# Even experts' weights in the relation products' buffer, with expert 0's loaded during the first gather

**Trace summary.** The page is one execution under the profiler, slowest core; times in us unless marked ns, Lnnn a source line. Parts: engine busy times, 40 slices in busy tenths (PEclk is TensorE's granted clock), DMA queues, the critical chain, the costliest instruction groups (busy, mean ns, idle before and its releaser), DMA issues. The chain is left out here.

```text
span 4487.9 us, 59668 instructions
## 1 busy us (share of the span) xinstructions
PE 3434.5 (77%) x18753; PEld 2624.6 (58%) x18753; DVE 1900.5 (42%) x5881; ACT 912.2 (20%) x2407; POOL 1689.3 (38%) x1769
## 2 busy tenths in 40 slices
PE   7999999455666666667999644556666788999996
PEld 3444444344555555665666444445555567999996
DVE  4555300123334444453555421223343445544687
ACT  2333333000000111112333200000000002444554
POOL 1000000566666666652222366666666660000000
PEclk9999999677767767777999877777888889999998
DMA  4333443333444445543333323333444454444333
GB/s 147 153 152 148 151 171 158 119 104 112 120 124 135 135 136 148 154 141 119 113 116 114 105 84 90 109 115 117 126 138 139 149 157 146 153 125 118 109 109 114
DMA packets 246926, 580.34 MB, mean 129 GB/s; under 512 B 45059, under 2 KB 130588, under 8 KB 232783
## 3 DMA queue, kind: packets, MB, share of 16 engines
q1 hardware_dynamic: 157504, 332.35, 22.2%
q0 software_dynamic: 85344, 238.92, 18.4%
q10 hardware_dynamic: 3760, 5.24, 0.4%
HBM read 384.29 MB, written 191.42 MB: 128 GB/s over the span
## 5 line engine op out<-in xcount | busy, mean ns | idle before, releaser
L931 POOL DMA_INDIRECT a_msg<-scratch_hrel,k_rel_row x782 | 757.3, 968 | 441.1 <-issue 213.3
L1655 POOL DMA_INDIRECT b_msg<-scratch_gx,k_src_row x782 | 771.5, 987 | 400.1 <-issue 220.7
L1005 PE MATMUL a_ps<-a_hit,a_msg 128*128 128x128 f32 x3128 | 570.6, 346 | 241.5 <-issue 167.3
L717 PE MATMUL r_psm<-k_w,r_xnT 128*128 128x512 f32 x1568 | 694.1, 598 | 10.4 <-ACT r_hst L681 9.5
L1005 PEld LDWEIGHTS a_ps<-a_hit,a_msg 128*128 128x128 f32 x3128 | 510.5, 250 | 284.1 <-issue 193.6
L1706 PE MATMUL b_ps<-b_hit,b_msg 128*128 128x128 f32 x3128 | 488.6, 317 | 224.7 <-DVE b_hit L1797 116.5
L1706 PEld LDWEIGHTS b_ps<-b_hit,b_msg 128*128 128x128 f32 x3128 | 468.6, 231 | 272.0 <-issue 138.5
L2109 PE MATMUL l_psg<-k_hall,k_whhT 128*128 128x125 f32 x4640 | 550.5, 277 | 5.2 <-DVE k_hall L2235 5.2
L2109 PEld LDWEIGHTS l_psg<-k_hall,k_whhT 128*128 128x128 f32 x4640 | 538.2, 193 | 5.7 <-DVE k_hall L2235 5.7
L717 PEld LDWEIGHTS r_psm<-k_w,r_xnT 128*128 128x128 f32 x1568 | 293.4, 191 | 354.5 <-issue 341.0
L1810 DVE TENSOR_TENSOR k_accT<-k_accT,b_ps 128x256 f32 x196 | 82.6, 421 | 637.2 <-DMA a_typ<-scratch_typ 451.7
(11 more groups left out here) (285 smaller groups left out, 3765.3 us busy)
## 6 DMA issues: line engine op xcount, KB each, us to landing
scratch_hrel<-r_hst SPq DMA_DIRECT2D x98, 1024.0 KB
l_xr<-scratch_xrow SPq DMA_DIRECT2D x146, 512.0 KB
scratch_xrow<-n_xs SPq DMA_DIRECT2D x50, 512.0 KB
a_typ<-scratch_typ SPq DMA_DIRECT2D x196, 96.0 KB
a_msg<-scratch_hrel,k_rel_row POOLq DMA_INDIRECT x782
b_msg<-scratch_gx,k_src_row POOLq DMA_INDIRECT x782
n_xb<-scratch_gx SPq DMA_DIRECT2D x48, 256.0 KB
scratch_xtab<-g_xn SPq DMA_DIRECT2D x49, 132.0 KB
```

The source lines that it names most:

```text
L717: mm = pe.matmul(psm[:, c % 4], xnT[:, u, kk], k.w[:, kk, c * 512:(c + 1) * 512], start=(kk == 0), stop=(kk == 1))
L931: pool.indirect_dma_start(msg[:, q, j], None, table, bass.IndirectOffsetOnAxis(ap=rows_of[:, g, j:j + 1].bitcast(U32), axis=0)).then_inc(s ...
L1005: mm = pe.matmul(ps[:, u, kk, 0:WIN], msg[:, g % SL, j, kk * P:(kk + 1) * P], hit[:, u, j], start=(j == 0), stop=(j == pieces(g)[-1]))
L1655: pool.indirect_dma_start(msg[:, q, j], None, rows_of, bass.IndirectOffsetOnAxis(ap=k.src_row[:, g, j:j + 1].bitcast(U32), axis=0)).then_i ...
```

**Old kernel.**

| What | us |
|---|---|
| Median of 3 runs | 4452.94 (4443.76 to 4460.74) |
| The profiled execution's own time | 4489.64 |
| Span of the profiled execution | 4487.9 |
| First gather, first to last message gather issued | 803.9 to 1999.0 |
| Experts' stage, first weight load to first product | 2058.15 to 2079.38 |
| Last first-layer product of the experts begins | 2505.9 |

**Computes.**

```python
# x = x + relation layer
h_all = jnp.einsum('nd,rdo->rno', layernorm(x), W_r)          # 16 relations
msg = h_all[edge_type, src] / deg[edge_type, dst][:, None]
x = x + segment_sum(msg, dst, N) + layernorm(x) @ W0_w.T + W0_b

# x = x + experts: 8 experts, top 1, capacity C = ceil(1.25 * T / E) = 977
idx, prb = argmax(softmax(h @ gate_w + gate_b)), max(...)
buf = zeros((E, C, D)).at[idx, pos_safe].set(h, mode='drop')   # D = 256
hmid = relu(einsum('ecd,edf->ecf', buf, w1) + b1[:, None, :])  # F = 1024
ybuf = einsum('ecf,efd->ecd', hmid, w2) + b2[:, None, :]
x = x + nan_to_num(ybuf[idx, pos_g] * (prb * kept)[:, None])

# then a graph convolution over the same edges, and an LSTM scan
...
```

**Modification.** One buffer for two stages, an earlier load, products after four blocks.

One half of the relation products' staging buffer becomes a tile of its own, `slab`, which stays allocated for the stages behind it. In the experts' stage it holds the weights of experts 0, 2, 4 and 6; odd experts keep a buffer of that stage. Expert 0's two weight matrices (1 MB each) are loaded into it on the sync queue at the middle slot of the first gather. Expert 1's are issued by ScalarE after the eighth of expert 0's sixteen activations, instead of at the start. TensorE turns the biases first, then four blocks of expert 0, and turns the other four behind every second of the first eight products. In the first gather the stores of the summed rows count on a semaphore of their own, so a scaled row's buffer is free once its own store has landed.

```diff
@@ stage_relations
-        hst = sb("r_hst", [P, 2, R * D], F32)
+        hst = (k.slab, sb("r_hst", [P, R * D], F32))
...
+def slab_weights(k, queue, w1, w2):
+
+    F = w1.shape[2]
+    queue.dma_start(k.slab[:, 0:2 * F].rearrange("p (k f) -> p k f", k=2),
+                    w1[0].rearrange("(k p) f -> p k f", p=P)).then_inc(k.s_slab, 16)
+    queue.dma_start(k.slab[:, 2 * F:].rearrange("p (f d) -> p f d", d=k.D),
+                    w2[0].rearrange("(f p) d -> p f d", p=P)).then_inc(k.s_slab, 16)
@@ stage_first, sync
                     for g in slots:
                         if along and g + 2 < NG:
                             types(g + 2)
+                        if g == slots[len(slots) // 2]:
+                            slab_weights(k, sp, w1, w2)
...
-                            sp.dma_start(halves(k.xtab[1 + t * P:1 + (t + 1) * P, k.DB:k.XW]), x1(t)).then_inc(s_d[t % XR], 16)
-                            sp.dma_start(halves(k.gx[t * P:(t + 1) * P, D:2 * D]), x1(t)).then_inc(s_d[t % XR], 16)
+                            sp.dma_start(halves(k.xtab[1 + t * P:1 + (t + 1) * P, k.DB:k.XW]), x1(t)).then_inc(S["dx"], 16)
+                            sp.dma_start(halves(k.gx[t * P:(t + 1) * P, D:2 * D]), x1(t)).then_inc(S["dx"], 16)
...
+                    sp.wait_ge(k.s_slab, 32)
@@ stage_first, scalar
-                            act.wait_ge(s_d[t % XR], 48 * (t // XR))
+                            act.wait_ge(s_d[t % XR], 16 * (t // XR))
@@ stage_experts
-        w1s, w2s = sb("w1s", [P, 2, 2, F]), sb("w2s", [P, 2, FB, D])
+        w1s = (k.slab[:, 0:2 * F].rearrange("p (k f) -> p k f", k=2), sb("w1s", [P, 2, F]))
+        w2s = (k.slab[:, 2 * F:].rearrange("p (f d) -> p f d", d=D), sb("w2s", [P, FB, D]))
...
+            if e:
+                queue.dma_start(w1s[u][:, :, :], w1[e].rearrange("(k p) f -> p k f", p=P)).then_inc(s_w[u], 16)
+                queue.dma_start(w2s[u][:, :, :], w2[e].rearrange("(f p) d -> p f d", p=P)).then_inc(s_v[u], 16)
             queue.dma_start(b2s[:, u], b2[e:e + 1].rearrange("o d -> (o d)").partition_broadcast(P)).then_inc(s_c[u], 16)
@@ stage_experts, tensor
-                for n in range(TB):
-                    turn(0, n)
                 pe.wait_ge(S["b"], 16)
                 pe.transpose(psy[:, 0, 0:EX * FB], b1r[:], k.ident[0:EX * FB, 0:EX * FB]).then_inc(S["bt"], 1)
+                for n in range(TB // HB):
+                    turn(0, n)
                 pe.wait_ge(S["bc"], 1)
...
                         mm.then_inc(S["h"], 1)
-                    pe.wait_ge(s_v[u], 16 * (e // 2 + 1))
+                        if e == 0 and i % 2 and i < 2 * (TB - TB // HB):
+                            turn(0, TB // HB + i // 2)
+                    if e:
+                        pe.wait_ge(s_v[u], 16 * ((e + 1) // 2))
@@ stage_experts, scalar
                 weights(act, 0)
-                weights(act, 1)
...
+                        if e == 0 and i == FB:
+                            weights(act, 1)
```

More of the change, by code:

```diff
@@ L577, in store @@
                             sp.dma_start(k.hrel[bass.ds(t * P, P), h * HW:(h + 1) * HW],
-                                         hst[:, u, h * HW:(h + 1) * HW]).then_inc(s_h[u], 16)
+                                         hst[u][:, h * HW:(h + 1) * HW]).then_inc(s_h[u], 16)
                     prime(k, sp, (*s_h, *s_n))
@@ L680, in tile @@
                             rest(k, act, S["mm"], NC * t + c + 1)
-                            act.copy(hst[:, u, c * 512:(c + 1) * 512], psm[:, c % 4]).then_inc(S["ea"], 1)
+                            act.copy(hst[u][:, c * 512:(c + 1) * 512], psm[:, c % 4]).then_inc(S["ea"], 1)
                             if c == 5 and more >= 1:
@@ L743, in stage_relations, with stage_first @@
         for_windows(k, "deg", deg.window, ended, lambda: run(True), fresh=k.degT)
-def stage_first(k, x, W0_b, gate_w, gate_b, table, rows_of):
+def slab_weights(k, queue, w1, w2):
[4 more added lines that the diff above has]
+                    w2[0].rearrange("(f p) d -> p f d", p=P)).then_inc(k.s_slab, 16)
+def stage_first(k, x, W0_b, gate_w, gate_b, table, rows_of, w1, w2):
     nc, D, NG, NT, EX = k.nc, k.D, k.NG, k.NT, k.EX
@@ L766, in stage_first @@
     nm = ("tok", "ld", "x0", "x1", "x2", "x3", "tp", "a", "st", "var", "std", "rec", "nm", "xn", "t2", "xt", "lg",
-          "rt", "ex", "pe", "sl", "xw", "li", "la", "gd", "wr", "tr", "d0", "d1", "d2", "d3")
+          "rt", "ex", "pe", "sl", "xw", "li", "la", "gd", "wr", "tr", "dx", "d0", "d1", "d2", "d3")
     S = {n: k.sem("g_" + n) for n in nm}
@@ L771, in stage_first @@
     s_s = [k.sem(f"g_s{u}") for u in range(SR)]
+    k.s_slab = k.sem("g_slab")
     TB = k.CS // P
@@ L980, in _ @@
                     for u in range(XR):
-                        sp.wait_ge(s_d[u], 48 * len(range(u, NT, XR)))
+                        sp.wait_ge(s_d[u], 16 * len(range(u, NT, XR)))
+                    sp.wait_ge(S["dx"], 32 * NT)
                 @block.tensor
@@ L1326, in weights @@
             u = e % 2
-            queue.dma_start(w1s[:, u], w1[e].rearrange("(k p) f -> p k f", p=P)).then_inc(s_w[u], 16)
-            queue.dma_start(w2s[:, u], w2[e].rearrange("(f p) d -> p f d", p=P)).then_inc(s_v[u], 16)
+            if e:
+                queue.dma_start(w1s[u][:, :, :], w1[e].rearrange("(k p) f -> p k f", p=P)).then_inc(s_w[u], 16)
+                queue.dma_start(w2s[u][:, :, :], w2[e].rearrange("(f p) d -> p f d", p=P)).then_inc(s_v[u], 16)
             queue.dma_start(b2s[:, u], b2[e:e + 1].rearrange("o d -> (o d)").partition_broadcast(P)).then_inc(s_c[u], 16)
@@ L1357, in _ @@
                     u = e % 2
-                    pe.wait_ge(s_w[u], 16 * (e // 2 + 1))
+                    if e:
+                        pe.wait_ge(s_w[u], 16 * ((e + 1) // 2))
                     for i in range(FB * HB):
@@ L1367, in _ @@
                         for kk in range(2):
-                            mm = pe.matmul(psh[:, i % 4, 0:z - a], w1s[:, u, kk, f * P:(f + 1) * P], xT[:, u, kk, a:z],
+                            mm = pe.matmul(psh[:, i % 4, 0:z - a], w1s[u][:, kk, f * P:(f + 1) * P], xT[:, u, kk, a:z],
                                            start=(kk == 0), stop=(kk == 1))
                         mm.then_inc(S["h"], 1)
-                    pe.wait_ge(s_v[u], 16 * (e // 2 + 1))
+                        if e == 0 and i % 2 and i < 2 * (TB - TB // HB):
+                            turn(0, TB // HB + i // 2)
+                    if e:
+                        pe.wait_ge(s_v[u], 16 * ((e + 1) // 2))
                     for n in range(TB):
@@ L1379, in _ @@
                         for f in range(FB):
-                            mm = pe.matmul(psy[:, n % 2, 0:D], hT[:, f, n * P:(n + 1) * P], w2s[:, u, f],
+                            mm = pe.matmul(psy[:, n % 2, 0:D], hT[:, f, n * P:(n + 1) * P], w2s[u][:, f],
                                            start=(f == 0), stop=(f == FB - 1))
@@ L2351, in gnn_moe_gcn_lstm @@
                 k.base = es("base", [1, k.NG], I32)
+                k.slab = es("slab", [P, k.R * k.D])
                 k.win_i, k.win_f = es("win_i", [P, 1], I32), es("win_f", [P, 1])
@@ L2364, in gnn_moe_gcn_lstm @@
                     table = k.hrel.rearrange("n (r d) -> (n r) d", r=k.R)
-                    stage_first(k, x, L0_gnn_W0_b, L0_ffn_gate_w, L0_ffn_gate_b, table, k.rel_row)
+                    stage_first(k, x, L0_gnn_W0_b, L0_ffn_gate_w, L0_ffn_gate_b, table, k.rel_row, L0_ffn_w1, L0_ffn_w2)
                     k.end_stage()
```

**Estimate beforehand.** The prediction took the kernel, where the change acts, to be bound by a start-up the experts' products wait for, then by TensorE. It summed 11 - 2 - 2 = 7 us less, giving 4445 us, range 4431 to 4460.

**After the run.** About level: a run takes 0.17% less time than it did.

| | Before | After |
|---|---|---|
| Median of 20 runs, us | 4452.18 (4438.22 to 4460.74) | 4444.56 (4437.97 to 4451.98) |
| Ratio, 95% interval | | 0.9983 (0.9976 to 0.9990) |
| Profiled span, us | 4487.9 | 4443.8 |
| First token gather to first product | 2059.66 to 2079.38: 19.7 us | 2041.55 to 2050.85: 9.3 us |
| First token gather to last scatter's issue | 485.9 us | 475.3 us |

A forecast was written before the change was run, and what follows sets the result against it.

The forecast's parts named there:

- the start's gain: Start of the experts' stage: first product at about 2068 instead of 2079.38, from four blocks and weights moved away; 11 us saved.
- what is gained at the start stays to the stage's end: Experts' stage: TensorE, busy 411.89 us of 418.50 after the start-up, keeps what the first product gains to the end.
- expert 1's weights, issued later, cost nothing: Experts' stage: issued some 10 us into expert 0, these weights have over 30 us to land and cost nothing.
- The four turns moved between the products: Expert 0's first products: the four other turns take 0.38 to 0.7 us each, 2 us given back.
- The load in the middle of the first gather: First gather: 2 MB need about 6 us of the DMA engines, but GpSimd runs seven groups ahead; cost taken as 2 us.
- The strongest way to the other side: First gather: the load stalls its chain by 15 us or more, GpSimd can't regain it, time 4461 us; slower given 0.06.
- the predicted total of 7 us: Whole kernel: 11 us gained at the start, less 2 for the turns and 2 for the load, 7 us less.

**Why the prediction was right, and which steps of it missed.**

The main cause of the gain is that the experts' first product starts 9.3 us after the first token gather is issued, instead of 19.7 us. It waits for four turned blocks instead of eight, and the gathers land sooner without 4 MB of weights beside them. TensorE is busy for nearly all of the stage behind it, so the stage, from its first token gather to its last scatter, takes 475.3 us instead of 485.9, 10.7 us less. The timed gain was 7.6 us (4.5 to 10.7).

- The prediction put the start's gain at 11 us, from four blocks instead of eight and from gathers that land sooner with 4 MB of weights out of their way. It was 10.4 us. With the four blocks kept but the weights of experts 0 and 1 loaded at the start again, the first product came at 12.7 us and the stage was 6.2 us shorter. With the loads moved but all eight blocks turned first, it came at 15.6 us, and the stage was 4.7 us shorter. Both parts are real. In the way to the 11 us two errors partly cancel: it counted four issues of 1.26 us from the first block to the fourth, where there are three (4.6 us in the trace, 2044.94 to 2049.56), and it left out the fourth block's own turn and copy, 1.3 us (2049.56 to 2050.85).
- That what is gained at the start stays to the stage's end, because TensorE bounds it, was right: 410.52 us of 417 busy at a clock of 1.00 after the change, 411.89 of 418.50 before.
- That expert 1's weights, issued later, cost nothing was right. ScalarE issued them from 2067.03 on, 42.7 us before the first product that needs them, and TensorE goes into that product at 2109.69 straight from a turn that starts at 2109.47.
- The four turns moved between the products were put at 2 us given back; after the change they cost 0.8 us net, 29.4 us for the 64 products with the turns against 28.6 us without them. The turns themselves were not far off: 1.6 us in the kernel with the four blocks alone, where the first eight products took 5.99 us, about as long as before (6.03 us). After the change these eight took 5.17 us, because the granted clock came back to 1.00 sooner. The prediction had no such term, and its 0.9 us paid for half of the turns.
- The load in the middle of the first gather was put at 2 us; this step missed. With the load made eight times, the gather issued 247 gathers in the stretch where it issued 248 without any, and the kernel was 0.9974 of the time before, not slower. One load costs at most 0.5 us, if the shorter experts' stage is worth its full length in time.
- The strongest way to the other side, a stall of the gather of 15 us or more that GpSimd can't regain, is ruled out by the same run.

How the gather hides the load is not shown in full. This is the trace after the change, the queue of sync, then GpSimd's issues, around the load:

```profile
1441.11 0.45 SPq L749 DMA_DIRECT2D k_slab<-in_L_ffn_w_dram  x1
1441.60 0.47 SPq L751 DMA_DIRECT2D k_slab<-in_L_ffn_w_dram  x1
1442.12 9.81 SPq L961 DMA_DIRECT2D a_typ<-scratch_typ  x2
```

```profile
1447.71 0.95 POOL L941 DMA_INDIRECT a_msg<-scratch_hrel,k_rel_row  x1 [0.30 <-issue]
1451.44 0.96 POOL L941 DMA_INDIRECT a_msg<-scratch_hrel,k_rel_row  x1 [2.78 <-remote]
1452.71 0.95 POOL L941 DMA_INDIRECT a_msg<-scratch_hrel,k_rel_row  x1 [0.30 <-issue]
```

GpSimd, which may run seven groups ahead, goes on for 6 us after the load's issue and then waits 2.78 us. Waits of that kind are a normal part of this stage: the kernel before has 27 of them of up to 3.5 us between 1400 and 2040. Behind the load VectorE waits 8.74 us for a sum, but the kernel before, without any load, has such waits of 8.35 and 9.09 us between 1434 and 1462. So this place does not show that the load held up the types or the sums; that it costs next to nothing is what the eight loads show.

With the measured terms the sum is 10.4 - 0.8 = 9.6 us, and the stage is 10.7 us shorter. Some 0.9 us of the rest is in expert 2, which takes 57.4 us from its first product to the next expert's before, with a second wait for ScalarE that ends at 2207.59, and 56.5 us in the four other kernels; one trace of before can't tell whether the change removes that wait. The timed gain is 7.6 us with 10.7 as its upper bound. That the predicted total of 7 us lay so close to it is partly luck, as both costs that lowered it were taken too high. The stated range, 4431 to 4460, also holds the 4452.18 us of before, so the time alone would not have borne out the mechanism; the first product's start does. What the 2 to 3 us are that separate the trace from the median was not settled, and they may be nothing but the interval. One stretch outside the experts' stage varies by as much from one execution to another: from the last scatter to the second layer's first message product it took 48.5 us before, 50.1 us after, and 48.0 to 50.8 us in three kernels with the same code there.

Two parts of the change were left out in no run, the shared buffer and the stores' own semaphore. The traces show no clear effect of either. The relation products, which write through the shared buffer, take 752.3 us from first to last before and 752.0 to 752.6 us in the three experiments; the 754.7 us after come from a profile whose other stages differ too. Before the change ScalarE sat idle ahead of none of the 49 scalings whose wait the new semaphore shortens.

The Trainium skill's page "DMA: Bandwidth & Descriptors" (section "Issuing engines are not separate DMA queues") says that DMAs issued from different engines still run on the same set of hardware engines. The trace agrees: token gathers issued by GpSimd, beside weights issued by ScalarE, let the first block be turned 6.4 us after the gather's issue, and 3.4 us once the weights were gone.

**What to carry to other kernels.**

A load at the start of a stage is paid for by whatever else must arrive there before the first product. Move it into an earlier stage in which the DMA engines have room (here a share of 0.47) and the issuing engine runs ahead, and let the first products begin with the part of their input that they need. When a change is worth a fifth of a per cent, compare the length of the stage it acts in, if other traces show that it repeats (here to 0.4 us), and use the medians only for the whole. A suspected cost of a few microseconds is best measured by making it eight times.

**What was not expected of the hardware.**

- A stage of indirect gathers of one row per partition kept its pace, 247 against 248 issues in 380 us, while 16 MB more were loaded in 350 us: 177 GB/s at a DMA share of 0.59, against 133 GB/s at 0.47. At a share of 0.96 in the start of the experts' stage, before the change, the slowest gather took 8.5 us to land, and 4.8 us without that load.
- The granted clock was at 0.50 (1.2 GHz, where 1.00 is 2.4) when the first product began, before the change as after it, and the first eight matmuls of 512 columns took 6.03 us before (row below) and 5.17 us after. It read 0.50 from 2081 to 2083 and 0.73 from 2083 to 2085 before, and 1.00 from 2054 to 2056 after, so, counted from the first product, it came back over 1 us sooner, which pays for part of the turns. The kernel with eight loads, which starts the stage in the same way, agrees with 5.08 us. With the four blocks alone, the weights loaded at the start again, the eight took 5.99 us, and with the loads moved alone all 64 products took 28.8 us against 28.6 before. Why the clock came back sooner only with both parts is not shown.

```profile
2079.38 6.03 PE L1368 MATMUL x_psh<-x_xT,x_w1s 128*128 128x512 f32 x8 [0.30 <-issue]
```
